# A causal mask moved from TensorE, ahead of the exponentials, to GpSimd, behind them

**Profile.** One profiled execution on the slowest core, in us unless ns is written; L12 is line 12 of the kernel. 1 busy time (PEld: TensorE's weight loads), 2 busy tenths in 40 slices (PEclk: granted clock), 3 DMA queues, 4 the chain that ended last, 5 costly groups with the idle time before them and its releaser, 6 DMA issues.

```text
span 551.8 us, 9190 instructions
## 1 busy us (share of the span) xinstructions
PE 451.0 (82%) x2888; PEld 272.1 (49%) x2888; DVE 292.6 (53%) x976; ACT 273.6 (50%) x386; POOL 211.4 (38%) x311
## 2 busy tenths in 40 slices
PE   2999489998998589839775479999999999999900
PEld 1556034555554355415432347666666666666600
DVE  5365898887886366826449833443232323322224
ACT  0567147997887365635666644323323332333215
POOL 0000021232146121884445413675555554454322
PEclk9999669999999787969867979999999999999975
DMA  8367784564659551620300114365433333333254
GB/s 288 82 206 226 211 348 145 176 217 134 173 145 61 121 161 38 145 24 2 103 13 2 30 21 114 36 47 55 58 60 59 49 50 56 57 57 45 25 156 168
DMA packets 49776, 57.44 MB, mean 104 GB/s; under 512 B 12577, under 2 KB 43425, under 8 KB 48178
## 3 DMA queue, kind: packets, MB, share of 16 engines
q1 hardware_dynamic: 34162, 39.64, 26.8%
q0 software_dynamic: 8544, 10.44, 13.4%
q10 hardware_dynamic: 7024, 6.77, 4.0%
HBM read 38.84 MB, written 18.16 MB: 103 GB/s over the span
## 4 chain that ended last, share of the span: by engine, by line
PE 47%; DVE 16%; DMA 11%; POOL 9%; issue 7%; ACT 5%; SPq 4%; ACTq 0%; POOLq 0%; DVEq 0%
PE PS L1271 14%; PE PS L1298 9%; DVE PS L825 6%; PE PS L1116 5%; PE PS L1077 5%; DMA sum_rows<-PT,IDXA 5%; SPq L488 3%; PE PS L1098 3%; DMA Q<-qk_parts 3%; POOL slot_token L579 2%; PE PS L1290 2%; DVE W L927 2%; POOL WLO L593 2%; PE PS L394 2%; PE PS L1151 2%
## 5 line engine op out<-in xcount | busy, mean ns | idle before, releaser
L825 DVE CUSTOM_DVE_ANT_0 PS<-PS,CB 128x512 f32<-128x512 f32 (+3 forms) x256 | 120.7, 513 | 55.2 <-PE PS L1077 50.6
L1271 PE MATMUL PS<-W,PT 128*128 x468 | 115.6, 384 | 7.5 <-issue 7.5
L676 ACT ACTIVATE PT<-PS 128x1024 f32<-128x1024 f32 x80 | 80.7, 1022 | 48.7 <-PE PS L1099 46.0
L646 POOL DMA_INDIRECT sum_rows<-PT,IDXA x39 | 62.1, 1591 | 86.3 <-ACT PT L789 67.6
L1077 PE MATMUL PS<-K,Q 96*128 96x512 bf16 (+3 forms) x256 | 68.0, 332 | 24.2 <-DVE MX L825 11.0
L1044 DVE SCALAR_TENSOR_TENSOR PT<-PS,CW,PT 128x512 f32<-128x512 f32 x39 | 29.3, 751 | 85.8 <-PE PS L1271 82.0
L1298 PE MATMUL PS<-W,PT 128*128 x312 | 73.8, 379 | 0.9 <-DVE PT L1048 0.9
L1098 PE MATMUL PS<-Q,K 108*128 108x512 bf16 (+3 forms) x256 | 64.7, 323 | 12.0 <-ACT PT L676 11.9
L1271 PEld LDWEIGHTS PS<-W,PT 128*128 128x128 f16 x468 | 44.6, 99 | 46.7 <-issue 10.4
L1298 PEld LDWEIGHTS PS<-W,PT 128*128 128x128 f32 x312 | 59.2, 190 | 12.6 <-issue 1.1
L546 POOL TENSOR_SCALAR NM<-MX 128x16 f32<-128x16 f32 x16 | 4.4, 272 | 145.0 <-DVE MX L825 144.6
(11 more groups left out here) (161 smaller groups left out, 630.1 us busy)
## 6 DMA issues: line engine op xcount, KB each, us to landing
W<-w1T SPq DMA_DIRECT2D x8, 1024.0 KB, 5.9
qk_parts<-W SPq DMA_DIRECT2D x16, 384.0 KB, 3.3
K<-qk_parts SPq DMA_DIRECT2D x96, 64.0 KB, 2.4
Q<-qk_parts SPq DMA_DIRECT2D x96, 64.0 KB, 2.4
W<-w2T SPq DMA_DIRECT2D x4, 1024.0 KB, 4.9
W<-xT SPq DMA_DIRECT2D x4, 512.0 KB, 6.5
x_rows<-X1S ACTq DMA_DIRECT2D x4, 512.0 KB, 3.0
sum_rows<-X ACTq DMA_DIRECT2D x4, 512.0 KB, 4.7
```

The lines of the kernel that those rows point to most:

```text
L646: pool.indirect_dma_start(acc_dram, bass.IndirectOffsetOnAxis(ap=IDXA[:, j, 0:1], axis=0), YS[j % TRIO], None, compute_op=ALU.add).then_in ...
L676: act.activation(PT[n][:, :], STb[slot_of(k, n)].rearrange("p a n -> p (a n)"), ACT.Exp).then_inc(s["exp"], 1)
L825: last = dve.tensor_tensor_reduce(src, src, maskS[:, TT * P - w:], 1.0, LOW, ALU.add, ALU.max, MX[p][:, h, i:i + 1])
L1271: last = mm(dst, XGT[j % TRIO][:, x_part, k, :], w1h[:, bass.ds(at, UNIT)], start=(k == x_part == w_part == 0), stop=(k == KC - 1 and x_pa ...
```

**Starting point.**

| | us |
|---|---|
| median of 3 runs | 554.51 (551.48 to 559.63) |
| profiled execution, its own time | 553.56 |
| its span | 551.8 |
| busy: TensorE | 451.0 (82%) |
| busy: TensorE weight load | 272.1 (49%) |
| busy: VectorE | 292.6 (53%) |
| busy: ScalarE | 273.6 (50%) |
| busy: GpSimd | 211.4 (38%) |

**Computes.**

```python
scores = jnp.einsum('bhtd,bhsd->bhts', q, k)            # (4, 16, 512, 512)
causal = jnp.tril(jnp.ones((T, T), dtype=bool))
scores = jnp.where(causal[None, None], scores, -jnp.inf)
attn = jax.nn.softmax(scores, axis=-1) * E ** (-0.5)
o = jnp.einsum('bhts,bhsd->bhtd', attn, v)
...
x = _layernorm(x + o @ w_proj + b_proj)
x = _layernorm(x + moe(x))                              # 8 experts, top 2
```

**Patch.** The mask matmul behind each score matmul of `ST` goes. GpSimd sets the masked half of each diagonal 128x128 block of the exponentials to zero in SBUF with `affine_select`, and `PV` waits for GpSimd in place of ScalarE. The selections of the first four groups stand behind `fill_v` in GpSimd's step, the fifth behind the first part of the scatters.

```diff
+            def cut(b, k, n):
+                v = b * NG + k - 2
+                pool.wait_ge(s["exp"], v * NTG + n + 1)
+                if n < 2:
+                    blocks = PT[n][:, :].rearrange("p (b c) -> p b c", b=2)[:, :, 0:P]
+                    steps = [[0, 2], [1, P]]
+                elif n < 4:
+                    blocks = PT[n][:, :].rearrange("p (b c) -> p b c", b=2)
+                    for at in (0, 3 * P):
+                        last = pool.affine_select(blocks[:, :, at:at + P], blocks[:, :, at:at + P], [[0, 2], [1, P]], ALU.is_ge, 0.0, base=0, channel_multiplier=-1)
+                    last.then_inc(s["cut"], 1)
+                    return
+                else:
+                    blocks = PT[n][:, :].rearrange("p (b c) -> p b c", b=4)[:, :, 0:P]
+                    steps = [[0, 4], [1, P]]
+                pool.affine_select(blocks, blocks, steps, ALU.is_ge, 0.0, base=0, channel_multiplier=-1).then_inc(s["cut"], 1)
...
             def step(b, k, tails=True, routing=True):
                 if live(b, k, 1):
                     fill_v(b, k)
+                if live(b, k, 2):
+                    for n in range(NTG - 1):
+                        cut(b, k, n)
                 if tails and k >= 2:
                     inverse_std(b - 1, k - 2)
                 if routing and k == 1:
                     scatter(b - 2, 0)
+                if live(b, k, 2):
+                    cut(b, k, NTG - 1)
                 if live(b, k, 0):
                     maxima(b, k)
...
             step(B, 0, False, False)
             for part in range(2):
                 scatter(B - 2, part)
-            residual(B - 1)
+            step(B, 1, False, False)
...
-                        mm(dst[:, at:at + T - j * P], K[g][0:SKM, h, j * P:(j + 1) * P], Q[g][0:SKM, h, j * P:T], start=True, stop=False)
-                        last = mm(dst[:, at:at + P], identb, maskT, start=False, stop=True)
+                        last = mm(dst[:, at:at + T - j * P], K[g][0:SKM, h, j * P:(j + 1) * P], Q[g][0:SKM, h, j * P:T], start=True, stop=True)
                 last.then_inc(s["ST"], 1)
 
             def PV(b, k, n, lag=2):
...
-                pe.wait_ge(s["exp"], v * NTG + (2, 4, 5)[n])
+                pe.wait_ge(s["cut"], v * NTG + (2, 4, 5)[n])
```

More of the change, by code:

```diff
@@ L213, in block_kernel @@
                  "mt", "at", "atc", "ap", "res", "x1", "xb", "tp", "xt", "lgp", "lg", "mc", "rkp", "rk", "mrun", "dve", "dl", "ex", "slots",
-                 "cnt", "var", "rs", "wts", "tab", "xh", "xl", "sq", "sqp", "f2", "root", "sc", "hi", "lo", "lop")
+                 "cnt", "var", "rs", "wts", "tab", "xh", "xl", "sq", "sqp", "f2", "root", "sc", "hi", "lo", "lop", "cut")
         s = {n: sem("b_" + n) for n in names}
```

**Forecast.** In attention TensorE, ScalarE and, later, GpSimd were taken to bind closely. Losses at scatters, last batch and end, less a few us of TensorE's saving, summed to about 20 us: 574 us forecast, range 556 to 594.

**Outcome.** The edit cost 4.6% of the run time.

With the change the kernel takes 582.24 us, the median of 10 runs (577.66 to 587.75), against 556.65 us before on the same chip (10 runs, 551.48 to 559.63). The ratio is 1.0456, with a 95% interval of 1.0409 to 1.0503: slower. The profiled execution took 580.95 us, its span is 579.1 us, and TensorE's mean granted clock over the span fell from 0.912 to 0.881. Ratios are taken from undisturbed executions alone, as some run a few per cent longer at a lower clock, so a ratio can differ a little from the quotient of two medians.

A forecast was written before the change was run, and what follows sets the result against it.

The forecast's parts named there:

- Near zero over the early units: Early units: GpSimd has room, but two selections before the second product group take over 1 us, about what TensorE saved.
- TensorE's saving: Attention stage: removing 16 mask matmuls a unit gives back about 1.0 us, 15 us in all, less where ScalarE binds.
- The price of a selection: GpSimd: 2,048 added elements a partition and unit at 2.3 to 3.1 ns, 4.7 to 6.3 us a unit, estimated from neighbours.
- If a select costs nearer 1 ns an element, it hides: Selections fit GpSimd's gaps, TensorE's saving shows early: about 550 us, within 2% of before (chance of within 2%: 0.26).
- Scatters ahead of the fifth selection: Step 1 of batches 2 and 3: four 1 us scatters stand ahead of the fifth selection, costing 3 to 5 us each.
- Last batch, GpSimd full: Last batch: GpSimd, already full, gets 5 us more in each of three to four steps, some 12 us.
- The end: End of the attention stage: the last unit's selections stand behind eight scatters, some 4 us.

**Why the prediction came out in number and not in its terms.**

Forecast were 574 us (556 to 594) and slower; measured were 582.24 us against 556.65, a ratio of 1.0456. The main cause of the loss is the place of the selections in GpSimd's fixed order, most of all in front of the layer norm's inverse standard deviation. With that one job of 1 us moved ahead of the third selection of its step, and every selection still made, the kernel took 566.86 us, 1.5% over before in place of 4.6%. The prediction did not have this term, and that its sum came within 9 us of the time is in part luck.

- **The missing term: the inverse standard deviation.** The prediction counted what waits for the selections, the products with V, and not what else stands behind them in GpSimd's step. In the fourth step of a batch VectorE needs the inverse standard deviation early; it came 5 us late, VectorE held back the row maxima, and TensorE stood still for 4.65, 4.65 and 5.67 us. The first such step took 18.7 us for 13.2 (GpSimd's work on one unit's maxima to that on the next; a unit is one sequence and four heads).
- **"Near zero over the early units": right.** Up to the seventh unit the two traces differ by 0.3 us, and a unit takes about 10 us in both.
- **TensorE's saving, 1.0 us a unit and a few us in the sum: mis-sized.** With no mask anywhere the kernel took 0.9967 of before (0.9925 to 1.001). An early unit gained 0.4 us, and of the 15 us only 2.5 were left at the first expert matmul; TensorE waited there 9.03 us for the load of Q, where it had waited 6.65, and 8.71 us for exponentials in the last batch, where it had waited 8.72. With the mask matmuls put back beside the selections the time was the same, 582.02 us.
- **The price of a selection, 2.3 to 3.1 ns an element and 4.7 to 6.3 us a unit: too high.** It is 405 ns for 256 elements and 642 ns for 512, 3.0 us a unit or 1.5 ns an element. The Trainium skill ("GPSIMD Engine Reference", section "Elementwise — side-by-side cycle accounting") puts loops of at most two operations at 1.03 cycles an element and the two-input `tensor_tensor` at 2.6, with section "Specifications" giving 1.2 GHz; by that, an estimate, 0.9 and 2.2 ns. The traces agree for the selection, which grows by 214 to 237 ns from 256 to 512 elements, 0.8 to 0.9 ns an element, and for the two-input addition, which takes 2.3. They do not agree for the scaling by a scalar held in SBUF, which has one input as wide as the tile and takes 3.1 (1567 ns for 512). The neighbours that the prediction took its price from were no bound.
- **"If a select costs nearer 1 ns an element, it hides": wrong.** It cost 1.5 ns an element, nearer to 1 than to the 2.3 to 3.1 of the forecast, and it did not hide. Even with each selection cut to one column of its block (20 us of selections for 48) the kernel took 572.22 us, 2.4% over before, and TensorE still stood idle for 4.21, 4.20 and 5.21 us in the same steps.
- **Scatters ahead of the fifth selection, 3 to 5 us each: right in mechanism and size.** The two steps took 4.9 and 3.2 us more; TensorE waited 3.99 us in the one and 2.29 us in the other. With the scatters moved ahead of the third selection the kernel took 575.64 us for 582.24; a part of the wait moved to the fourth selection (3.15 us).
- **Last batch, GpSimd full, some 12 us: the step that failed in size.** The forecast's own factors, 5 us in each of three to four steps, give 15 to 20; it took 12 and named no reason. Measured, the four steps took 5.7 us more, of which 3.2 in the step with the scatters, priced apart, and 3.1 in the step with the late standard deviation; the two others together took 0.6 us less. GpSimd is nearly full only around the scatters and weight splits (16.93 of 20 us from 240 to 260 us, 10.72 in the 20 us ahead); in the rest it waits, and a selection fits there.
- **The end, some 4 us: right in kind.** It was 6.0 us, with TensorE waiting 7.48 us for selections behind eight scatters; 2.4 of the 6.0 are in the last projection, which took 6.17 us for 3.72 because the granted clock was lower there (0.58 from 334 to 340 us, 1.00 before).

The term that was too large (12 us for the last batch, of which nothing is left beside the scatters and the standard deviation) and the one that was missing (15 us) hid each other in the sum. That the loss came from less TensorE work by way of the clock is excluded: with the mask matmuls put back it was the same. How much of it came by the clock after the waits is not: from 60 us to the first expert matmul the granted clock was 0.87 before, 0.81 with the change and 0.84 with the standard deviation moved ahead. With both jobs, the standard deviation and the scatters, moved ahead of the third selection the kernel took 563.52 us, and 1.4% (0.5 to 2.3) remains. The profiled executions of this kernel and of before differ by 11.0 us: 5.6 us at the end of the attention stage, with waits of 3.16 and 4.69 us for selections behind scatters, and 5.4 us in the expert stage, with a wait of 3.77 us for gathered rows and a lower clock in one stretch. How this rest divides between work, waits and clock was not separated.

**What to carry to other kernels.**

When work is put on an engine with time to spare, write out what stands behind it in that engine's order, and for each entry who needs it and when: an instruction that waits delays all of these, however short it is (here 1 us of layer norm was worth 15 us of the 26). Before moving work off a busy engine, time the kernel with that work simply left out: without any mask this one was 0.3% faster, which cannot be told from none, and as long as the order of the rest stays no place for the mask is likely to do better.

**What the runs showed of the hardware.**

- `affine_select` on GpSimd takes 188 ns for 2 elements, 405 to 428 for 256 and 642 for 512 (float32 in SBUF): about 0.19 us and 0.8 to 0.9 ns an element, while a scaling of 512 float32 elements by a scalar held in SBUF takes 1567 ns on the same engine, 3.1 ns an element.
- Less matmul work did not come back as clock or time: with no mask at all the mean granted clock was 0.875 to 0.898 in ten runs, and 0.897 to 0.910 in the undisturbed runs of before on the same chip. With the change TensorE came out of its idle 4.65 us at its lower level of 1.2 GHz: the granted clock is 0.50 from 142 to 147 us and 1.00 from 148.5 to 151 us, and a pair of 96x384 matmuls took 0.61 us at 142.12 where a pair ahead of the wait took 0.39. From 140 to 180 us it is 0.85 with the change and 1.00 before. A saving ahead of a stage can be lost inside it: the expert stage took 236.8 and 236.5 us in two profiled executions, in each of which TensorE waited near 380 us for gathered rows (3.88 and 3.77 us) at a lower clock (0.88 and 0.83 from 380 to 400 us); before it took 231.1, with no such wait over 1 us and a clock of 1.00 there. With the scatters alone moved ahead it took 234.1, with a like wait of 3.65 us (at 402 us) and the clock at 1.00.
